# A running sum of log decays, spread along the free axis: four transposes of a broadcast column in place of four products with a triangle of ones

### Which function is being tuned?

```python
beta = jax.nn.sigmoid(x @ b_proj_w.T)
g = -jnp.exp(A_log) * jax.nn.softplus(x @ a_proj_w.T + dt_bias)
...
def step(S, inp):
    q_t, k_t, v_t, g_t, b_t = inp
    S = S * jnp.exp(g_t)[..., None, None]
    kv = jnp.einsum('bhk,bhkv->bhv', k_t, S)
    dv = (v_t - kv) * b_t[..., None]
    S = S + k_t[..., None] * dv[..., None, :]
    o_t = jnp.einsum('bhk,bhkv->bhv', q_t, S)
    return (S, o_t)
```

### What was edited?

`PA[1]` gets the running sum from the finished column `G`, each column broadcast to a 128x128 tile and transposed, where it was the product of the broadcast column of `g` with the triangle. TensorE waits for `G` first. Nothing else differs.

```diff
                 if slot == 1:
                     wait_prior("vn_ready", n)
-                    for c in range(NC):
-                        mm = pe.matmul(PA[1][:, cols(c)], g[:, c:c + 1].broadcast_to([D, D]), tri, start=True, stop=True)
+                    pe.wait_ge(s["G_ready"], n + 1)
+                    for c in range(NC):
+                        mm = pe.transpose(PA[1][:, cols(c)], G[:, c:c + 1].broadcast_to([D, D]), ident)
                     mm.then_inc(s["Gbc_p"], 1)
```

### What did one profiled run look like?

One profiled execution on the slowest core, in us unless ns is written; L12 is line 12 of the kernel. 1 busy time (PEld: TensorE's weight loads), 2 busy tenths in 40 slices (PEclk: granted clock), 3 DMA queues, 4 the chain that ended last, 5 costly groups with the idle time before them and its releaser, 6 DMA issues.

```text
span 1405.9 us, 26628 instructions
## 1 busy us (share of the span) xinstructions
PE 1262.9 (90%) x8312; PEld 985.6 (70%) x8312; DVE 1095.4 (78%) x3448; ACT 749.5 (53%) x1956; POOL 649.3 (46%) x645
## 2 busy tenths in 40 slices
PE   2789999999999999999999999999974947999997
PEld 1578878888888888888888888888863833444443
DVE  2678888888888888888888887888642267888886
ACT  2455666666556666655666665655431003666664
POOL 4444444555454445555544445543210002777776
PEclk9999999999999999999999999999995558999999
DMA  2000000001000000000000000100001000222221
GB/s 79 31 17 16 24 31 25 24 30 34 24 24 24 33 24 26 31 31 24 24 25 32 24 27 26 34 25 10 17 9 61 0 1 23 75 75 75 80 78 44
DMA packets 36167, 46.28 MB, mean 33 GB/s; under 512 B 4432, under 2 KB 20944, under 8 KB 36048
## 3 DMA queue, kind: packets, MB, share of 16 engines
q1 hardware_dynamic: 31952, 36.33, 7.8%
q0 software_dynamic: 4096, 8.40, 2.1%
HBM read 19.02 MB, written 17.30 MB: 26 GB/s over the span
## 4 chain that ended last, share of the span: by engine, by line
PE 37%; DVE 30%; issue 15%; POOL 12%; ACT 4%; DMA 1%; DVEq 1%; POOLq 0%; ACTq 0%; SPq 0%
PE bank L551 5%; DVE x L878 4%; DVE st L864 3%; DVE conv_k L887 3%; PE bank L573 3%; POOL Vn L448 3%; POOL Vn L445 3%; POOL Vn L446 3%; PE bank L634 2%; DVE conv_v L887 2%; PE bank L485 2%; POOL qg L454 2%; PE bank L505 2%; PE bank L702 2%; PE bank L482 2%
## 5 line engine op out<-in xcount | busy, mean ns | idle before, releaser
L702 PE MATMUL bank<-w,kT 128*128 128x512 f32 x512 | 221.4, 594 | 1.0 <-DVE wt L1143 1.0
L374 POOL TENSOR_TENSOR rstd<-ms,minus_half 128x4 f32<-128x4 f32 x32 | 32.2, 1007 | 350.1 <-DVE ms L1028 350.1
L702 PEld LDWEIGHTS bank<-w,kT 128*128 128x128 f32 x512 | 95.3, 189 | 126.6 <-issue 103.6
L551 PE MATMUL bank<-T,Bt 128*128 128x128 f32 x1280 | 178.1, 282 | 4.8 <-ACT T L768 2.1
L551 PEld LDWEIGHTS bank<-T,Bt 128*128 128x128 f32 x1280 | 157.7, 192 | 28.1 <-ACT T L768 18.5
L387 POOL DMA_INDIRECT h_in<-table_dram,idx x128 | 125.1, 977 | 57.6 <-issue 31.1
L1000 DVE TENSOR_TENSOR Ym<-bank,cst 128x512 f32<-128x512 f32 x160 | 109.2, 683 | 40.8 <-PE bank L551 40.8
L844 ACT ACTIVATE Kd<-bank,gcur 128x128 f32<-128x128 f32 x256 | 68.3, 408 | 134.6 <-PE bank L702 94.5
L768 ACT ACTIVATE T<-bank 128x512 f32<-128x512 f32 x128 | 76.5, 597 | 116.7 <-PE bank L573 116.7
L573 PE MATMUL bank<-Ym,Rl 128*128 128x128 f32 x768 | 108.2, 284 | 26.0 <-DVE Ym L1000 16.5
L782 ACT ACTIVATE Rl<-bank 128x512 f32<-128x512 f32 x128 | 75.9, 593 | 92.6 <-PE bank L560 92.6
(11 more groups left out here) (181 smaller groups left out, 3204.0 us busy)
## 6 DMA issues: line engine op xcount, KB each, us to landing
hall<-h_in SPq DMA_DIRECT2D x32, 256.0 KB, 2.3
x_dram<-x2T SPq DMA_DIRECT2D x32, 256.0 KB, 2.0
kT<-x_dram SPq DMA_DIRECT2D x32, 256.0 KB, 2.7
out_dram<-qg SPq DMA_DIRECT2D x32, 256.0 KB, 2.4
h_in<-table_dram,idx POOLq DMA_INDIRECT x128, 2.5
w<-weights_dram SPq DMA_DIRECT2D x1, 844.5 KB, 4.7
cst<-consts_dram SPq DMA_DIRECT2D x1, 768.0 KB, 6.1
logit_dram<-lg SPq DMA_DIRECT2D x32, 16.0 KB
```

The costliest lines, as they stand in the source:

```text
L374: pool.tensor_tensor(dst, src, minus_half[:, :], ALU.pow).then_inc(dst_ready, 1)
L551: mm = pe.matmul(PY[:, cols(c)], Bt[:, q % 2, c], T[:, c], start=True, stop=True)
L702: mm = pe.matmul(bank[2 * c + k][:, :], xb[:, q, c * D:c * D + D], w[:, W_EXP + PE_BANK * k:W_EXP + PE_BANK * (k + 1)], start=True, stop=True)
```

### What were the times without the change?

| | |
|---|---|
| time, median of 3 runs | 1407.48 us (1405.63 to 1408.21) |
| span of the profiled execution, first to last instruction | 1405.9 us |
| TensorE matmul busy | 1262.9 us, 90% |
| VectorE busy | 1095.4 us, 78% |
| chain that ended last | TensorE 37%, VectorE 30%, issue 15%, GpSimd 12% |
| L505, all 256 instructions | 35.0 us busy, 0.3 us idle before |
| L560, four transposes in the sequence at 776.68 | 4 instructions; the next group starts at 777.12 |
| L573 with Ym and R0, idle before it | 0.6 us in all |

### What was predicted before the run?

The prediction took the chain L551, Ym on VectorE, L573 as the bound: of 14 us from shorter products, 1 us remained, plus perhaps half a microsecond of hidden issue gaps. It forecast 1406.2 us, between 1403 and 1408.6.

### What happened to the run time?

About level: a run takes 0.49% more time than it did.

The changed kernel takes 1414.67 us (median of 6 runs, 1411.07 to 1417.32), the kernel before 1408.3 us (6 runs, 1405.63 to 1409.38): a ratio of 1.0049, with a 95% interval of 1.0034 to 1.0064. It is slower by about 6.4 us. The profiled execution spans 1410.6 us, 4.7 us more than that of before.

A forecast was written before the change was run, and what follows sets the result against it.

The forecast's parts named there:

- L573 reads Ym, and the shorter products become a wait for Ym: Block inversion's first step: TensorE's product L573 needs VectorE's masked copy Ym, so most of the 14 us saving becomes waiting.
- 0.03 us in each of 32 sequences, 1 us in all: TensorE behind Ym: L607 should start near 774.42 instead of 774.45, Ym's end plus 0.10 and 0.99 us.
- The added wait on G costs nothing: TensorE before the four transposes: G's copy ends at 771.81, 0.85 us before they could begin.
- VectorE, busy from Ym on, gains nothing: VectorE, busy from the masked copy Ym to its copy of S, was to gain nothing.
- A few short issue gaps would be hidden in the wait, which may add half a microsecond: TensorE in front of L573: short issue gaps vanish in the wait for Ym, perhaps half a microsecond more gained.
- The strongest way to the other side: a slower restart of TensorE, 0.1 us in each sequence, 1410 us: After the wait for Ym, TensorE restarts 0.1 us slower per sequence, giving 1410 us; chance of slower: 0.09.

### Why was the prediction wrong: what TensorE does got faster, and its code came too late?

The main cause of the 6.4 us: TensorE waits for its own instructions each time that it returns to the top of the pipeline's loop, which holds four sequences a pass. The trace of the changed kernel shows it in five gaps of 0.92 to 1.38 us, 5.3 us together, in front of the first transposes of a pass, where the kernel before has none; the 16 KB packet of code that came 10 us ahead of the loop's top before now comes in the last two microseconds. A transpose is half as many instructions as a product of two fp32 tiles, so even with the added wait the program has 7 instructions fewer in each unrolled sequence: 28 in the loop and 43 ahead of it. That shifts the loop against the borders of the packets, which hold 256 instructions each. Its end lies 88 instructions behind the last border, where it lay 159 behind.

That the place and not the work is the cause was shown from both sides. With 28 idle instructions put ahead of the pipeline, where TensorE has nothing to do, the kernel before took 1415.73 us against 1409.01: not one instruction of its loop differed, and TensorE stopped for 1.06 to 1.35 us in each of five passes, 6.2 us in all. With 99 such instructions the changed kernel took 1406.22 us against 1408.93 of the kernel before: its loop then lay within eight packets, none was loaded while it ran, and no gap was left. The kernel before, placed so that its loop too lies within eight packets, took 1409.02 us. So the change by itself is worth 2.8 us, and the place of its code cost about 8.5 us (1414.67 against 1406.22).

Point by point:

- "L573 reads Ym, and the shorter products become a wait for Ym": right. In the sequence traced after the change L573's products start 0.06 us behind the end of Ym, and the idle time in front of them rose from 0.6 to 4.6 us in all, of which the profile names 0.9 us as a wait for Ym.
- "0.03 us in each of 32 sequences, 1 us in all": the right step with a term too small. Measured in the trace after, the products behind Ym finish 0.07 us sooner; with code loading out of both kernels it was 0.076 us for each sequence, 2.3 us over 30. The forecast took 0.10 us from the end of Ym to the start of L573, from another stall of the same sequence; here it was 0.06.
- "The added wait on G costs nothing": right. G is there 0.86 us before the transposes begin; only the first sequence waited for it, for 0.3 us.
- "VectorE, busy from Ym on, gains nothing": it was no use as a bound. The period shortened by what TensorE gained, though this was not traced further.
- "A few short issue gaps would be hidden in the wait, which may add half a microsecond": this is the step that failed. The sum counted only what TensorE and VectorE do around L573, took issue gaps for a small thing that the change would cover, and put the bringing of TensorE's code at nothing without a reason. The change moved the code, and 5.3 us of new issue gaps came in front of L540, the first transposes of a pass, which the forecast left out.
- "The strongest way to the other side: a slower restart of TensorE, 0.1 us in each sequence, 1410 us": the side came true, the way did not. The restart was quicker than forecast.

The rows of before could not have given the loss, since the kernel before shows no such gap. They could have given the warning: the profile of before counts 71 packets on TensorE's code queue, so its loop was being loaded again and again while it ran, and the change takes instructions out of that loop.

The Trainium skill's page "Runtime: NRT & Kernel Launch", section "Instruction fetch mechanics", says that TensorE's instruction memory holds 2048 instructions and is filled in blocks of 256, and that a taken branch whose target lies outside the current two blocks stalls until it has been fetched. The runs here agree with the size and with the block: loops of 1976 and of 2004 instructions that lay within eight packets fetched nothing, the same loops across nine packets had 9 packets in each pass, and the two gaps that mark a border were 2048 instructions apart. The stall at a branch shows in the five gaps right behind the branch back to the loop's top, but the kernel before took the same branch without one. The page also says that there are only two such blocks and that loading is purely sequential; for TensorE the runs disagree, since a loop over eight packets ran five passes, from 335 to 955 us, without one.

What stays open. The gaps at the loop's top were between none and 3.53 us where the loop ended 88 to 108 instructions behind a border, and none where it ended 159 or 187 behind one; why the packet is then asked for so late was not found. The distance from the loop's top to the first border changes along with that of its end, so the runs do not tell which of the two decides. Nor was it tested whether the data transfers at the same place delay it (77 GB/s from 332 to 336 us, 74 in the kernel before). Not all of the 6.4 us is placed either. In the profiled runs, which differ by 4.7 us, the five returns to the top take 5.6 us more from start to start; less the gain of the shorter products, the stretch from the first sequence's first transposes to the 30th's is 3.0 us longer (901.7 against 898.7). Another 0.8 us lies ahead of it and 0.9 us behind it, where no cause was found; of the changed kernel's other five runs there is no trace. And the changed kernel moved by 160 instructions, its loop within eight packets but ending 8 instructions ahead of a border, took 1411.74 us where at most 1408.5 was expected: its only gap, 2.91 us on leaving the loop, was followed by a stretch at the lower clock (0.50), and the two together cost 5.7 us in the traced run.

### What carries over to other kernels?

A change that adds or removes instructions on an engine whose loop is loaded in pieces also moves that loop's code, and the move can outweigh the change: 28 idle instructions ahead of the loop cost 6.7 us here, more than twice what the change gains. When a small change costs more than any of its rows, look for idle time put down to "issue" at the loop's first instructions and a few groups behind them, and at when the packets of the code queue come. To learn what a change is worth, compare both versions with their loops placed alike; here loops of 1976 and 2004 TensorE instructions that lay within eight packets needed no loading while they ran, and the one that ended 8 instructions ahead of a border paid for it on leaving.

### What did the runs show of the hardware?

- TensorE keeps eight packets of 16 KB of code: the loops within eight had no packet on its queue from 335 to 955 us, those across nine had 43 to 45 in the same stretch.
- A border 24 instructions behind the loop's top cost a gap of 1.06 to 1.56 us in each pass; at borders 52 to 123 instructions behind it there was none.
- On leaving the loop 8 instructions ahead of a border TensorE stood for 2.91 us, 41 ahead for 0.84 us, 69 ahead not at all. Behind the 2.91 us its granted clock was 0.50 from 960 to 964 us; behind the gaps of 0.92 to 1.38 us at the loop's top it stayed at 1.00.
- 185 instructions of waits that are met at once kept TensorE busy until 22.9 us, 256 until 30.7 us, 0.11 us for each of the 71 between them; 71 alone fitted into the idle time before 15.4 us.
